# A graph layer on one core: the two blocks behind the edge loop written as one block, and the residual added by TensorE

### What does this kernel compute?

```python
xn = _layernorm(x)
# gnn: attention over the edges (8 heads), then Wo, bo, residual xn, batch norm over the nodes
r = concat(xn[src], xn[dst], edge_attr) @ Wr.T + br
q, k, v = xn @ Wq.T + bq, r @ Wk.T + bk, r @ Wv.T + bv
attn = segment_softmax(einsum(q[dst], k) / 8, dst)
o = segment_sum(v * attn, dst) @ Wo.T + bo + xn
gnn = (o - mean(o, 0)) * rsqrt(var(o, 0) + 1e-5) * gamma + beta
# mix: linear attention over the nodes (8 heads), then a projection
q, k, v = split(xn @ w_qkv)
qf, kf = elu(q) + 1, elu(k) + 1
mix = (qf @ (kf.T @ v)) / (qf @ sum(kf) + 1e-6) @ w_proj + b_proj
x = x + gnn + mix
# feed-forward: ternary weights, rows rounded to 8 bits
return x + bitlinear(round_clamp(relu(bitlinear(_layernorm(x), w_up))), w_down)
```

### What does the change do?

`mix_and_sums` and `finish` become one block, `ending`. Loads of `w_qkv` go into the edge loop. Its keys, values and queries are made in three fp32r products from the split parts `xT_hi`, `xT_lo` and the split weights, in place of one fp32 product. The table sums of a tile are turned two tiles behind the keys (`turn_g(t - 2)`), their scales hold the division, and GpSimd does one table. Attention runs between the queries. The projection is made in `bk`, where `turn_back` adds the normalised output; there TensorE also adds `x` itself, loaded to `res`; `b_proj` is added to `beta`. Cut to its core:

```diff
@@ edges
+                if p in (20, 30, 40):
+                    third = (p // 10 - 1) % 3
+                    sp.dma_start(w_raw[:, :, third * D:(third + 1) * D],
+                                 w_qkv.rearrange("(c p) o -> p c o", p=P)[:, :, third * D:(third + 1) * D]).then_inc(w_in, 16)
...
+            act.wait_ge(w_in, 48)
+            act.wait_ge(v_done, ET)
+            for half in range(2):
+                act.activation(Me_hi[:, :, half * D:(half + 1) * D], w_raw[:, :, (half + 1) * D:(half + 2) * D],
+                               ACT.Copy).then_inc(w_high, 1)
...
-            for c in range(C):
-                dve.tensor_tensor(xnT[:, c, :], xT_hi[:, c, :].bitcast(F32), xT_lo[:, c, :].bitcast(F32), ALU.add)
+            for half in range(2):
+                dve.wait_ge(w_high, half + 1)
+                dve.tensor_tensor(Me_lo[:, :, half * D:(half + 1) * D], w_raw[:, :, (half + 1) * D:(half + 2) * D],
+                                  Me_hi[:, :, half * D:(half + 1) * D].bitcast(F32), ALU.subtract)
@@ ending, VectorE (mix_and_sums and finish before)
+            table_maxima(0)
+            for t in range(NT):
+                before_exp(t, D, k_done, t + 1)
+                table_scales(t)
+                first_part(t)
+                if t >= 2:
+                    dve.wait_ge(kv_added, t - 1)
+                after_exp(t, kf[:, t % 2, :], D)
+                if t >= 1:
+                    add_parts(t - 1)
+                if t == 3:
+                    own_weights()
+                if t + 1 < NT:
+                    table_maxima(t + 1)
...
-            def add_projection(t):
-                dve.wait_ge(p_done, t + 1)
-                dve.wait_ge(res_in, 48)
-                dve.tensor_tensor(res[:, t, :], pb[t % 2][:, :], res[:, t, :], ALU.add).then_inc(res_done, 1)
...
+            for j in range(len(QJ)):
+                queries(j)
+                if j >= 4:
+                    weigh(j - 4)
+            weigh(8)
+            weigh(9)
@@ ending, ScalarE
+            for t in range(NT):
+                exp(t, D)
+                parts(t)
+                copy_v(t)
...
+                if t + 1 < NT:
+                    table_exp(t + 1)
+                if t >= 2:
+                    copy_g(t - 2)
@@ ending, TensorE
+            def keys_values(to, t, col0):
+                for k in range(C):
+                    x_high, x_low = xT_hi[:, k, t * P:(t + 1) * P], xT_lo[:, k, t * P:(t + 1) * P]
+                    pe.matmul(to[:, :], x_high, w_hi[:, k, col0:col0 + D], start=k == 0, stop=False)
+                    pe.matmul(to[:, :], x_high, w_lo[:, k, col0:col0 + D], start=False, stop=False)
+                    last = pe.matmul(to[:, :], x_low, w_hi[:, k, col0:col0 + D], start=False, stop=k == C - 1)
+                return last
...
+            def project(t):
+
+                pe.wait_ge(x_in, 48)
+                pe.wait_ge(yT_done, NT)
+                if t >= 2:
+                    pe.wait_ge(added, t - 1)
+                pe.matmul(bk[t % 2][:, :], ident[:, :], res[:, t, :], start=True, stop=False)
+                for c in range(C):
+                    pe.matmul(bk[t % 2][:, :], qfT[:, c, t * P:(t + 1) * P], wp[:, c, :], start=False, stop=False)
+
             def turn_back(t):
-                pe.wait_ge(oT_done, len(OJ))
                 if t < NT // 2:
                     pe.wait_ge(norm_a, C)
                 else:
                     pe.wait_ge(norm_b, C)
-                if t >= 2:
-                    pe.wait_ge(added, t - 1)
-                pe.matmul(bk[t % 2][:, :], ident[:, :], res[:, t, :], start=True, stop=False)
                 for c in range(C):
                     last = pe.matmul(bk[t % 2][:, c * P:(c + 1) * P], oT[:, c, t * P:(t + 1) * P], ident[:, :],
                                      start=False, stop=c == C - 1)
...
+            for t in range(NT):
+                if t >= 2:
+                    pe.wait_ge(high, t - 1)
+                keys_values(kb[t % 2], t, 0).then_inc(k_done, 1)
+                if t >= 1:
+                    pe.wait_ge(v_copied, t)
+                keys_values(vb, t, D).then_inc(v_done, 1)
+                if t >= 1:
+                    add_kv(t - 1)
+                if t >= 2:
+                    turn_g(t - 2)
+            for j in range(len(QJ)):
+                queries(j)
...
+                if j >= 4:
+                    attend(j - 4)
+                if j >= 5:
+                    turn_y(j - 5)
+            for j in range(len(OJ)):
                 output(j)
+                if j < 2:
+                    attend(8 + j)
+                if j < 3:
+                    turn_y(7 + j)
...
+            project(0)
+            project(1)
             turn_back(0)
             turn_back(1)
             for i in range(NT + 2):
                 if 0 <= i - 1 < NT:
                     turn_x(i - 1)
+                if i + 2 < NT:
+                    project(i + 2)
+                if 0 <= i - 1 < NT:
                     up(i - 1)
                 if i >= 2:
                     turn_h(i - 2)
```

More of the change, by code:

```diff
@@ L75, in layer, with lies_over @@
         stored = [top.enter_context(nc.semaphore(f"stored{i}")) for i in range(2)]
+        w_in = top.enter_context(nc.semaphore("w_in"))
         ident = keep("ident", [P, P])
+        def lies_over(*tensors):
+            with ExitStack() as place:
+                return [place.enter_context(nc.sbuf_tensor(name, shape, F32)) for name, shape in tensors]
+        xnT, = lies_over(("xnT", [P, C, NP]))
+        xT_lo = keep("xT_lo", [P, C, NP], F32R)
+        oT, = lies_over(("oT", [P, C, NP]))
+        xT_hi = keep("xT_hi", [P, C, NP], F32R)
+        res, wp = lies_over(("res", [P, NT, D]), ("wp", [P, C, D]))
+        M_hi = keep("M_hi", [P, C, 2 * D], F32R)
+        M_lo = keep("M_lo", [P, C, 2 * D], F32R)
         with ExitStack() as early:
@@ L1512, in finish @@
         bsd = sb("bsd", [P, C, 6])
-        w_raw = sb("w_raw", [P, 2, 2 * D])
-        w_mid = sb("w_mid", [P, 2, 2 * D])
+        ident_b = sb("ident_b", [P, P], BF16)
+        ones = sb("ones", [P, P])
+        eps = sb("eps", [P, 1])
+        with ExitStack() as sums_only:
+            rows = sb("rows", [P, 2, TABLES, TROW], where=sums_only)
+            part = sb("part", [P, 2, TABLES, D], where=sums_only)
+            v2 = sb("v2", [P, 2, D], where=sums_only)
+            g = sb("g", [P, 2, D], where=sums_only)
+            kf = sb("kf", [P, 2, D], where=sums_only)
+            v1 = sb("v1", [P, 2, H, HW], where=sums_only)
+            nmax = sb("nmax", [P, H], where=sums_only)
+            dif, scl, den = (sb(n, [P, TABLES, H], where=sums_only) for n in ("dif", "scl", "den"))
+            scl2 = sb("scl2", [P, 2, TABLES, H], where=sums_only)
+            whole, zero, safe, inverse = (sb(n, [P, H], where=sums_only) for n in ("whole", "zero", "safe", "inverse"))
+            has = sb("has", [P, 2, H], where=sums_only)
@@ new lines, in ending @@
+        ys, fy = sb("ys", [P, 2, D]), sb("fy", [P, 2, D])
+        b = [ctx.enter_context(nc.psum_tensor(f"b{i}", [P, D], F32)) for i in range(8)]
+        kb, vb, gb, kvb = b[0:2], b[2], b[3], b[4:8]
+        ob, tb = [[kvb[0], kvb[1]], [vb, kvb[2]]], kvb[3]
+        ring = [kb[0], kb[1], gb]
+        R = len(ring)
+        bk, ph, py, pt, pht, pw = [vb, kvb[0]], [kvb[1], kvb[2]], [kvb[3], kb[0]], kb[1], gb, kvb[1]
+        rows_in = [sem(f"rows_in{i}") for i in range(2)]
+        Wo_in, col_in, x_in, fw_in, cst = (sem(n) for n in ("Wo_in", "col_in", "x_in", "fw_in", "cst"))
@@ new lines, in ending @@
+        wq_high, wq_low, y_done, y_scaled, y_turned, yT_done, xn_added = (sem(n) for n in (
+            "wq_high", "wq_low", "y_done", "y_scaled", "y_turned", "yT_done", "xn_added"))
+        o_done, oT_done, var_done, sd_done, fit_done, norm_a, norm_b, summed_w, total, w_done = (sem(n) for n in (
+            "o_done", "oT_done", "bn_var", "bn_sd", "bn_fit", "norm_a", "norm_b", "summed_w", "w_total", "w_done"))
+        back, added, fvar, fsd_done, frstd, xn_done, xr_done, xq_done, x_turned, xT_done = (sem(n) for n in (
+            "back", "added", "f_var", "f_sd", "f_rstd", "xn_done", "xr_done", "xq_done", "x_turned", "xT_done"))
@@ L1550, in finish, with q_ready @@
+        h_done, relu_done, hq_done, h_turned, hT_done, fy_done, ys_done, y_ready, y_last = (sem(n) for n in (
             "h_done", "relu_done", "hq_done", "h_turned", "hT_done", "fy_done", "ys_done", "y_ready", "y_last"))
         block = ctx.enter_context(nc.Block())
+        QJ = [(c, n0, nn) for n0, nn in NCH for c in range(C)]
         OJ = [(c, k, n0, nn) for c in range(C) for k, (n0, nn) in enumerate(NCH)]
+        def q_ready(t):
+            return 4 * min(t // 4 + 1, 3)
         @block.sync
@@ L1555, in _, with load_rows @@
         def _(sp):
-            sp.dma_start(w_raw[:, 0, :].rearrange("p (c f) -> p c f", c=C),
-                         w_up.rearrange("(c p) f -> p c f", p=P)).then_inc(w_in, 16)
```

(233 more changed lines are left out.)

467 lines of the change are left out of this document (110 added, 357 removed).

### Where does the old version spend its time?

One profiled execution on the slowest core, in us unless ns is written; L12 is line 12 of the kernel. 1 busy time (PEld: TensorE's weight loads), 2 busy tenths in 40 slices (PEclk: granted clock), 3 DMA queues, 4 the chain that ended last, 5 costly groups with the idle time before them and its releaser, 6 DMA issues. The chain is left out here.

```text
span 1832.5 us, 26947 instructions
## 1 busy us (share of the span) xinstructions
PE 1648.3 (90%) x7206; PEld 1211.0 (66%) x7206; DVE 1260.3 (69%) x3214; ACT 1056.4 (58%) x3732; POOL 678.5 (37%) x713
## 2 busy tenths in 40 slices
PE   7989979999999999999999999999988377788876
PEld 6867767777777777777777777777766133454343
DVE  6875727677878888788878888788866355432456
ACT  3881225666776777777776777767767234310034
POOL 0001225545555555555555555556554100000001
PEclk9989989989999999999999999999998688899986
DMA  5664327555666566666666666666663522300001
GB/s 182 207 227 154 118 76 236 182 169 190 215 207 214 196 202 217 206 212 201 212 208 214 206 203 220 208 216 201 201 196 107 182 89 88 108 1 0 24 12 45
DMA packets 129670, 300.28 MB, mean 164 GB/s; under 512 B 29088, under 2 KB 50727, under 8 KB 129522
## 3 DMA queue, kind: packets, MB, share of 16 engines
q0 software_dynamic: 63600, 180.17, 29.2%
q1 hardware_dynamic: 60738, 107.59, 19.3%
q10 hardware_dynamic: 5184, 10.81, 1.6%
HBM read 271.40 MB, written 66.58 MB: 184 GB/s over the span
## 5 line engine op out<-in xcount | busy, mean ns | idle before, releaser
L1195 ACT ACTIVATE wv<-vv,expd 128x64 f32<-128x64 f32 x1256 | 316.6, 334 | 2.8 <-ACT expd L1181 0.2
L1207 ACT ACTIVATE old<-old,expd 128x64 f32<-128x64 f32 x1256 | 307.7, 333 | 0.0
L1139 POOL DMA_INDIRECT merge<-new,put_id x157 | 162.1, 1033 | 300.2 <-DVE new L1365 266.9
L1408 PE MATMUL psV<-M_hi,efT_hi 128*128 128x512 f32 x628 | 260.0, 414 | 0.0
L1408 PE MATMUL psK<-M_hi,efT_hi 128*128 128x512 f32 x628 | 253.8, 404 | 6.3 <-ACT efT_hi L1165 6.3
L1409 PE MATMUL psV<-M_lo,efT_hi 128*128 128x512 f32 x628 | 253.6, 404 | 0.0
L1409 PE MATMUL psK<-M_lo,efT_hi 128*128 128x512 f32 x628 | 249.3, 397 | 0.0
L1110 POOL DMA_INDIRECT old<-merge,dst_id x157 | 155.4, 990 | 127.7 <-DMA merge<-new,put_id 97.9
L1181 ACT ACTIVATE expd<-diff 128x32 f32<-128x32 f32 (+1 forms) x79 | 18.1, 230 | 307.4 <-DVE diff L1346 307.4
L1110 POOL DMA_INDIRECT kv<-kv_table,src_id x157 | 159.0, 1013 | 73.4 <-issue 47.8
L1110 POOL DMA_INDIRECT qc<-q_table,dst_id x157 | 158.9, 1012 | 53.5 <-issue 47.8
(11 more groups left out here) (271 smaller groups left out, 3226.4 us busy)
## 6 DMA issues: line engine op xcount, KB each, us to landing
efT<-in_ef_turned_dram SPq DMA_DIRECT2D x78, 512.0 KB
merge<-empty ACTq DMA_DIRECT2D x4, 2640.0 KB, 10.0
rows<-merge SPq DMA_DIRECT2D x40, 264.0 KB, 3.5
row_block<-dst_rows POOLq DMA_DIRECT2D x13, 768.0 KB, 5.8
dst_line<-dst_rows SPq DMA_DIRECT2D x78, 128.0 KB
end_line<-end_rows SPq DMA_DIRECT2D x78, 128.0 KB
kv_table<-kv_out SPq DMA_DIRECT2D x10, 512.0 KB, 3.2
raw<-in_L_gnn_Wr_dram SPq DMA_DIRECT2D x12, 256.0 KB, 4.6
```

The costliest lines, as they stand in the source:

```text
L1139: pool.indirect_dma_start(out=merge[2 * (p % 2) + u][:, :], out_offset=bass.IndirectOffsetOnAxis(ap=put_id[:, t:t + 1], axis=0), in_=new[p ...
L1195: act.activation(wv[:, u, h * DH:(h + 1) * DH], vv[p % 2][:, u, h * DH:(h + 1) * DH], ACT.Copy, scale=expd[p % 2][:, u, 0, h:h + 1]).then_ ...
L1207: act.activation(rows, rows, ACT.Copy, scale=expd[p % 2][:, u, 1, h:h + 1]).then_inc(old_scaled, 1)
L1408: pe.matmul(out[:, :], efT_hi[b][:, u, c, :], Me_hi[:, c, col:col + D], start=c == 0, stop=False)
```

### How fast was the old version?

| | |
|---|---|
| median of the runs | 1819.14 us |
| the profiled execution's own time | 1834.51 us |
| its span in the profile | 1832.5 us |
| mean granted TensorE clock, share of full speed | 0.948 |
| PE busy | 1648.3 us (90%) |
| DVE busy | 1260.3 us (69%) |
| ACT busy | 1056.4 us (58%) |
| POOL busy | 678.5 us (37%) |
| last edge product ends, first product of `mix_and_sums` starts | 1428.33 us, 1447.02 us |
| first product of `finish` starts | 1711.14 us |

### What did the forecast say?

Behind the edge loop the prediction took nothing as bound by one engine alone. Gains and costs of 57 + 10 + 79 - 5 - 40 summed to 101 us less, for a forecast of 1720 us, range 1697 to 1748.

### Did it help?

Change in run time: -6.7%.

The changed kernel takes 1694.86 us (median of 10 runs, 1688.78 to 1706.39), the kernel before beside it 1817.37 us (median of 10 runs, 1809.08 to 1823.76). The ratio is 0.933, with a 95% interval of 0.9305 to 0.9355: 122.5 us less. That is faster than the lower end of the predicted range, 1697 us, by 2 us.

A forecast was written before the change was run, and what follows sets the result against it.

The forecast's parts named there:

- The key stage: Loop over keys and values behind the edge loop: without TensorE's wait for g, 8.5 us a tile, about 57 us gained.
- The early weights: Wait for w_qkv ahead of the first key product: 18.7 us, to shrink by about 10 us.
- The queries and what stood behind them: Queries, attention, projection and change of blocks: 125.8 us, to become 47 for queries with attention between them, so 79 us go.
- What comes back: Time returning in later stages: some 5 us in the output stage, and some 40 us for the moved projection.
- the output stage: Output product stage behind queries and attention: some 5 of the 79 us come back there.
- the first two projections: Projections of the first two of ten tiles: expected to cost 4 us.
- the feed-forward ring: Feed-forward loop through all engines, clock 0.73: the projection put there adds about 4.5 us more a tile in eight tiles.
- The way to slower: TensorE at 1.2 GHz throughout: triple products 5.1 us each, projections 9 us a tile, about 1830 us; slower given 0.03.

### Why was the prediction right and where it was wrong?

The direction and the mechanisms were right, and the size was not. The prediction summed 101 us and the kernel gained 122.5 us. The gain has one main cause and three smaller ones, less what came back. The main cause is that TensorE no longer waits for a tile's table sums g: with g turned in its tile's own step again, and the rest of the change kept, the kernel took 1750.54 us against 1694.86 us, so this order alone is worth 55.7 us of the 122.5. Second, queries and attention lost the projection and the change of blocks. That stretch fell from 125.75 to 41.43 us, and 39.5 us came back where the projection went. That the stretch fell by the work that left it is read from records; no run put that work back, and none tested the joining of the two blocks by itself. Third, the early load of w_qkv brought the first product 10.5 us closer to the end of the edge loop. Fourth, three fp32r products in place of one fp32 product gave 8 to 10 us, not clear of the noise and in part inside the second (1704.70 us with fp32 products put back).

**The key stage, predicted to gain 57 us at 8.5 us a tile, gained 66.** This is the largest mis-sized term. Ten tiles took 80.36 us, 8.04 a tile: 4.6 us of the miss. The other 4.4 us were lost in the prediction's own sum, since ten tiles at 8.5 us are 85 us, which is 61.4 and not 57 below the 146.4 us of before. In the tile itself the prediction reckoned 7.7 us for TensorE's work and added 0.8 us for waits that it did not name; TensorE was busy for 7.38 us a tile and idle for 0.66. Its 7.7 us came from the lengths of records that overlap: from start to start, at full clock, twelve fp32r products take 2.75 us, one add 0.89 us and one turn 0.36 us, and a tile with no wait took 6.84 us in all. Slow products in the first tile and behind the two longest waits (3.11 and 2.04 us) raise the mean. In the last two tiles, 7.42 and 7.46 us long, the pace is VectorE's, which the prediction did not count: its rows stand without a gap at 7.48 us a tile (shown below).

**The early weights, predicted to save 10 us, saved 10.5.** TensorE's idle time between the last edge product and the first key product fell from 18.69 to 8.16 us. With the sum for xnT put back in place of the split of the weights it was 7.00 us, so the early load is what saved, and the split costs 1.2 us more than the sum did.

**The queries and what stood behind them, predicted to fall to 47 us and so to gain 79, fell to 41.43 and gained 84.3.** That the projection and the change of blocks would leave this stage was right, and what the prediction left in it was 5.6 us too high. The placing of attention between the queries has next to no part in it: with attention put behind all queries the stretch took 43.89 us and the kernel 1695.22 us.

**What comes back, predicted as 9 us in the output stage (5, and 4 for the first two projections) and 36 us in the feed-forward ring, was 10.5 and 29.0 us.** Of the 10.5 us, 3.7 us are an output product that the border of the stages left out before. That the projection would lie on the path of the ring was right: with it left out for eight of the ten tiles the kernel took 1669.11 us, 25.8 us less, and a tile of the ring at full clock fell from 10.05 to 6.61 us. The size was wrong because the clock of the old ring was taken for the new one. The prediction took 4.5 us a tile, more than the 3.60 us of a projection at full clock, since the ring ran at a clock of 0.73 and its residual matmul took 1.71 us. With the projection in it TensorE has in each tile a residual matmul and a projection without a gap, 4.4 us at full clock. The granted clock of the stage is 0.87, and five of the eight projections take 3.4 us, the others 4.0 to 5.1 us. Where the low clock stayed it did cost time: without the projection a tile took 7.97 us at a granted clock of 0.81 and 6.61 us at 1.00. That the ring without the projection is nearly as long as the ring before (76.76 and 75.42 us) says nothing against this, for the residual matmul now stands at another place in it.

**The way to slower, TensorE at 1.2 GHz throughout, did not occur, but its mechanism is real.** With the sums turned in their own step the granted clock of the key stage was 0.77, and products behind each wait of 4.6 us stood 0.42 us apart. With the wait gone it was 0.92, and 0.23 us is the rule. So a part of the 55.7 us is clock that the order gave back. Of the 58.8 us by which the stage grew, 43.0 us are idle time of TensorE and 15.8 us busy time, mostly longer products; no run has the one without the other.

The steps that failed are thus sizes: the key stage by 9 us, the queries by 5, what came back by 5 or 6. All three erred to the same side, and a range of 51 us around the sum missed the time by 2 us.

### What carries over to other kernels?

A result that other engines make for TensorE should be asked for as late as its buffers allow: two tiles of delay were worth 55.7 us here, cheaper products some 8 to 10 us. Work that moves into a stage with a low clock should not be priced at that clock alone: here the granted clock rose from 0.73 to 0.87 with the added work, and the length at full clock (eight times 3.43 us, 27.4 us) came nearer to the 29.0 us measured than the 36 us predicted. And a product put in a ring that waits for other engines can cost its whole length: here it did, standing between two waits that stayed as they were.

### What did the runs show of the hardware?

VectorE's adds of two SBUF tensors were slower beside GpSimd's. In the key stage of the kernel after, GpSimd does three operations for each tile. The timeline of VectorE, then that of GpSimd, over the same tile:

```profile
1477.89 0.69 DVE L1410 TENSOR_TENSOR part<-rows,scl 128x512 f32<-128x512 f32 x1
1478.50 0.68 DVE L1378 SCALAR_TENSOR_TENSOR kf<-b,big 128x512 f32<-128x512 f32 x1
1479.10 0.93 DVE L1418 TENSOR_TENSOR part<-part 128x512 f32<-128x512 f32 x1
1480.07 1.42 DVE L1420 TENSOR_TENSOR part<-part 128x512 f32<-128x512 f32 x1
1481.58 1.60 DVE L1425 TENSOR_TENSOR g<-part 128x512 f32<-128x512 f32 x1
...
1485.37 0.69 DVE L1410 TENSOR_TENSOR part<-rows,scl 128x512 f32<-128x512 f32 x1
```

```profile
1477.94 1.55 POOL L1339 TENSOR_TENSOR part<-rows,scl 128x512 f32<-128x512 f32 x1 [2.80 <-DVE scl L1404]
1479.45 1.49 POOL L1342 TENSOR_TENSOR v<-v,has 128x512 f32<-128x512 f32 x1
1481.02 1.61 POOL L1346 TENSOR_TENSOR part<-part,v 128x512 f32<-128x512 f32 x1
```

No row of VectorE has idle time ahead of it, and the tile takes 7.48 us. Each of the three adds (L1418, L1420, L1425) ends 0.54 to 0.55 us after one of GpSimd's operations ends (1480.03 after 1479.49, 1481.49 after 1480.94, 1483.18 after 1482.63). The same three groups by line with their mean ns, first in the kernel after, then with the sums turned in their own step, where VectorE waits for ScalarE ahead of them and GpSimd is done by then (in the tile from 1498.53 us on, GpSimd ends at 1509.87 us and the first add starts at 1509.97 us):

```profile
L1425 DVE TENSOR_TENSOR g<-part 128x512 f32<-128x512 f32 x10 | 15.1, 1506 | 0.9
L1420 DVE TENSOR_TENSOR part<-part 128x512 f32<-128x512 f32 x10 | 13.5, 1345 | 0.3
...
L1418 DVE TENSOR_TENSOR part<-part 128x512 f32<-128x512 f32 x10 | 9.1, 908 | 0.0
```

```profile
L1418 DVE TENSOR_TENSOR part<-part 128x512 f32<-128x512 f32 x10 | 6.9, 692 | 27.4 <-ACT part L1673 27.4
L1425 DVE TENSOR_TENSOR g<-part 128x512 f32<-128x512 f32 x10 | 6.9, 692 | 0.9
L1420 DVE TENSOR_TENSOR part<-part 128x512 f32<-128x512 f32 x10 | 6.9, 692 | 0.3
```

The overlap costs VectorE 0.908 + 1.345 + 1.506 - 3 x 0.692 = 1.68 us a tile. In the Trainium skill, the page "SBUF — State Buffer", section "Who interferes with whom", says that a VectorE instruction with two SBUF inputs contends with a GpSimd instruction that reads SBUF, that the port pair they share is an exclusive lock, and that issue order decides who blocks. The ends of the adds in this trace agree, each 0.54 to 0.55 us behind the end of an operation of GpSimd. That the key stage would be shorter without this overlap is argued, not shown: no run took GpSimd's operations away.

An fp32 product costs nearly four times an fp32r one of its shape. At full clock four fp32 matmuls of 512 columns take 3.43 us from start to start (the projection above), 0.86 us each, and an fp32r one starts 0.23 us after the last. In the Trainium skill, the page "FP8 and Floating Point Precision", section "TensorE Precision Notes", gives four passes for true fp32. The measured ratio, 0.86 over 0.23, is 3.7, somewhat less. This bounds what three split products can bring, about 0.17 us of each 0.86 us.
